# Row numbers in place of rows between the router, the experts and the combine step of a graph layer

## The diff under test

Each node gets two row numbers, n and n + ZR, and `z` is stored at both. The update stage scatters only these 4-byte numbers into `ids_kept`, which the setup stage has filled with numbers of spare rows; the spare rows of `z_kept` are written with zeros in the node stage. The route stage is gone; a short plan of owners and starts is made at the head of the expert stage. There ScalarE's queue loads the 128 row numbers of a tile, GpSimd gathers the rows of `z_kept` by them and later scatters the outputs to the same numbers in `outs_kept`, so that the combine stage reads both outputs in node order with plain DMAs. The expert bias is added by VectorE as it takes the product out of PSUM, from a copy of the biases on all partitions (2 MB). In the combine stage TensorE and GpSimd have no work, ScalarE only takes the square roots, and VectorE does the rest. The edge stage's first 24 gathers are issued in the node stage, behind the last store of the projections; their buffers are kept through the update stage, which uses them for its attention tiles.

```diff
 NE = 16
 FE = 512
 MT = (2 * N + NE * (P - 1)) // P
-DEEP = 4
+DEEP = 8
+BUFS = 4
 SET = 2
-CAP = N + P
-assert MT % DEEP == 0 and NE % SET == 0
+CAP = (N + P - 1) // P * P + P
+SPARE = (NE + BUFS) * P
+ZR = N + SPARE
+IDS = NE * CAP + MT * P
+assert MT % DEEP == 0 and DEEP % BUFS == 0 and NE % SET == 0 and MT == NE * BUFS
 SCALE = float(HD) ** 0.25
...
+                sp.dma_start(d["ids"][0:NE * CAP, :].rearrange("(e j) a -> e (j a)", e=NE), spare_ids[:, :]).then_inc(spare_kept, 16)
+                sp.dma_start(d["ids"][NE * CAP:IDS, :].rearrange("(e j) a -> e (j a)", e=NE), rest_ids[:, :]).then_inc(spare_kept, 16)
...
+                nc.gpsimd.iota(spare_ids[:, :], pattern=[[0, CAP // P], [1, P]], base=N, channel_multiplier=P).then_inc(spare_made, 1)
+                nc.gpsimd.iota(rest_ids[:, :], pattern=[[1, BUFS * P]], base=N + NE * P, channel_multiplier=0).then_inc(spare_made, 1)
...
+                for p in range(2):
+                    pool.wait_ge(p_stored[p], 16 * ((NT + 1 - p) // 2))
+                for slot in range(2 * G):
+                    gather_rows(nc, c, d, ahead["hid"], ahead["rows_in"], slot // G, slot % G)
...
+                sp.wait_ge(acc_cleared, 1)
+                sp.dma_start(d["z"][N:N + SPARE, :].rearrange("(k n) e -> n k e", n=P),
+                             c["acc"][:, 0, 0:D].unsqueeze(1).to_broadcast([P, SPARE // P, D])).then_inc(spare_kept, 16)
                 sp.dma_start(c["bv_all"][:, :], rows(a["bqkv"], P, D, 2 * D)).then_inc(weights_in, 16)
...
+                pe.wait_ge(acc_cleared, 1)
                 for bank in ps_s + [ps_tail]:
-                    nc.tensor.matmul(bank[:, :], c["zeros"][:, 0:P], c["zeros"][:, :], start=True, stop=False, skip_group_check=True)
+                    nc.tensor.matmul(bank[:, :], c["acc"][:, 0, 0:P], c["acc"][:, 0, 0:512], start=True, stop=False, skip_group_check=True)
...
+def gather_rows(nc, c, d, hid, rows_in, q, u):
+    n = G if q < NQ - 1 else GE
+    slot = (q % 2) * G + u
+    for lane in range(LANES):
+        r = edge_rows(n, lane, u)
+        col = q * LANES * G + lane * n + u
+        nc.gpsimd.indirect_dma_start(
+            out=hid[slot][0:r, lane, :], out_offset=None, in_=d["proj"][:, :],
+            in_offset=bass.IndirectOffsetOnAxis(ap=c["src"][0:r, col:col + 1].bitcast(U32), axis=0)).then_inc(rows_in[slot][lane // 2], 16)
...
-            for q in range(NQ):
-                n = G if q < NQ - 1 else GE
-                for u in range(n):
-                    slot = (q % 2) * G + u
+            for q in range(2 if first else 0, NQ):
+                for u in range(G if q < NQ - 1 else GE):
...
-                            out=hid[slot][0:r, lane, :], out_offset=None, in_=d["proj"][:, :],
-                            in_offset=bass.IndirectOffsetOnAxis(ap=c["src"][0:r, col:col + 1].bitcast(U32), axis=0)).then_inc(rows_in[slot][lane // 2], 16)
+                    gather_rows(nc, c, d, hid, rows_in, q, u)
         @block.tensor
...
-                    sp.dma_start(d["z"][f * P:f * P + r, :], z[b][0:r, :]).then_inc(stored[b], 16)
+                    for k in range(2):
+                        sp.dma_start(d["z"][k * ZR + f * P:k * ZR + f * P + r, :], z[b][0:r, :]).then_inc(stored[b], 16)
                     sp.wait_ge(s["xr_ready"], f + 1)
                     sp.dma_start(d["xr"][f * P:f * P + r, :], xr[b][0:r, :]).then_inc(stored[b], 16)
...
                 for e in range(NT):
                     b, r = e % FIN, rows_of(e)
                     pool.wait_ge(s["row_ready"], e + 1)
-                    pool.wait_ge(s["z_ready"], e + 1)
                     for k in range(2):
                         nc.gpsimd.indirect_dma_start(
-                            out=d["rows"][:, :], out_offset=bass.IndirectOffsetOnAxis(ap=row[b][0:r, k:k + 1].bitcast(U32), axis=0),
-                            in_=z[b][0:r, :], in_offset=None).then_inc(placed[b], 16)
+                            out=d["ids"][:, :], out_offset=bass.IndirectOffsetOnAxis(ap=row[b][0:r, k:k + 1].bitcast(U32), axis=0),
+                            in_=id_of[0:r, e, k:k + 1], in_offset=None).then_inc(placed[b], 16)
...
+                sp.dma_start(w["b2_all"][:, :, :].rearrange("n e h -> n (e h)"), rows(a["eb2"], P, NE * D)).then_inc(b2_in, 16)
                 for j in range(NE // SET):
...
+                pe.wait_ge(plan_made, 1)
+                for k in range(2):
+                    last = nc.tensor.matmul(ps_plan[0:1, k * MT:(k + 1) * MT], plan[0:MT, k:k + 1], c["ident"][0:MT, 0:MT], start=True, stop=True)
+                last.then_inc(plan_turned, 1)
+                pe.wait_ge(plan_ready, 1)
                 turn(0, 0, 0)
...
+                    start = act.value_load(c["start"][0:1, bass.ds(t, 1)], min_val=0, max_val=NE * CAP + MT * P - P)
+                    if known(t, DEEP):
+                        act.wait_ge(y_out[p], 16 * i)
+                    act.dma_start(ids[p][:, :], d["ids"][bass.ds(start, P), :]).then_inc(ids_in[p], 16)
+                act.wait_ge(plan_ready, 1)
                 for p in range(DEEP):
-                    load(p, p)
+                    load(p, 0, p)
...
+                    if known(t, 2) and known_before(t, MT - DEEP + 2):
+                        load(*ahead_of(t, i, p, DEEP - 2))
...
+                def take(t, i, p):
+                    e = dve.value_load(c["owner"][0:1, bass.ds(t, 1)], min_val=0, max_val=NE - 1)
                     dve.wait_ge(down_done, t + 1)
-                    if known(t, DEEP):
-                        dve.wait_ge(y_out[p], 16 * i)
-                    nc.vector.tensor_copy(y[p][:, :], ps_y[p][:, :]).then_inc(y_ready, 1)
+                    if known(t, BUFS):
+                        _, i_then, p_then = ahead_of(t, i, p, -BUFS)
+                        dve.wait_ge(y_out[p_then], 16 * (i_then + 1))
+                    nc.vector.tensor_tensor(y[p][:, :].unsqueeze(1), ps_y[p][:, :].unsqueeze(1), w["b2_all"][:, bass.ds(e, 1), :], ALU.add).then_inc(y_ready, 1)
...
+                dve.wait_ge(tables_made, 2)
+                link(nc.vector.tensor_tensor(tiles_i[:, :], c["fill"][:, :], later[:, :], ALU.subtract))
+                link(nc.vector.tensor_scalar(tiles_i[:, :], tiles_i[:, :], P.bit_length() - 1, None, ALU.arith_shift_right))
+                link(nc.vector.tensor_copy(tiles[:, :], tiles_i[:, :]))
...
+                dve.wait_ge(plan_turned, 1)
+                nc.vector.tensor_copy(c["owner"][:, :], ps_plan[0:1, 0:MT])
+                nc.vector.tensor_copy(c["start"][:, :], ps_plan[0:1, MT:2 * MT]).then_inc(plan_ready, 1)
+                nc.vector.tensor_tensor(gap[:, :].unsqueeze(2), c["gate_v"][:, :, 1:2], c["gate_v"][:, :, 0:1], ALU.subtract).then_inc(gap_ready, 1)
+                dve.wait_ge(plan_ready, 1)
                 place(0, 0)
                 copy_zT(0, 0)
+                dve.wait_ge(b2_in, 16)
...
+                def gather(t, i, p):
+                    pool.wait_ge(ids_in[p], 16 * (i + 1))
+                    if known(t, BUFS):
+                        pool.wait_ge(turned, t - BUFS + 1)
+                    carry_wait(pool, c["carrier_pool"])
+                    nc.gpsimd.indirect_dma_start(
+                        out=z[p][:, :], out_offset=None, in_=d["z"][:, :],
+                        in_offset=bass.IndirectOffsetOnAxis(ap=ids[p][:, 0:1].bitcast(U32), axis=0)).then_inc(z_in[p], 16)
+                def scatter(t, i, p):
+                    pool.wait_ge(y_ready, t + 1)
+                    carry_wait(pool, c["carrier_pool"])
+                    nc.gpsimd.indirect_dma_start(
+                        out=d["outs"][:, :], out_offset=bass.IndirectOffsetOnAxis(ap=ids[p][:, 0:1].bitcast(U32), axis=0),
+                        in_=y[p][:, :], in_offset=None).then_inc(y_out[p], 16)
+                for p in range(BUFS - 1):
+                    gather(p, 0, p)
                 def body(t, i, p):
-                    pool.wait_ge(y_ready, t + 1)
-                    pool.dma_start(d["outs"][bass.ds(t * P, P), :], y[p][:, :]).then_inc(y_out[p], 16)
+                    if known_before(t, MT - BUFS + 1):
+                        gather(*ahead_of(t, i, p, BUFS - 1))
+                    scatter(t, i, p)
...
+                def load(j):
+                    q = j % QUEUE
+                    n, r = shape(j)
+                    if j >= QUEUE:
+                        sp.wait_ge(centred, j - QUEUE + 1)
+                    sp.dma_start(o1[q][0:r, 0:n, :], pair_rows(d["outs"], j)).then_inc(outs_in[q], 16)
+                    sp.dma_start(o2[q][0:r, 0:n, :], pair_rows(d["outs"], j, ZR)).then_inc(outs_in[q], 16)
+                    if j >= QUEUE:
+                        sp.wait_ge(res_ready, j - QUEUE + 1)
...
+                dve.wait_ge(gamma_in, 16)
+                for j in range(NJ):
+                    q, p = j % QUEUE, j % 2
+                    n, r = shape(j)
+                    dve.wait_ge(outs_in[q], 32 * (j // QUEUE + 1))
```

(90 more changed lines are left out.)

469 lines of the change are left out of this document (138 added, 331 removed).

## What the kernel has to compute

```python
xn = layernorm(x)
e = relu(concat(xn[src], edge_attr) @ W1 + b1) @ W2 + b2      # per edge, 512 hidden
agg = segment_sum(e, dst) / max(count, 1)                      # per node
y1 = layernorm(relu(concat(xn, agg, u) @ W3 + b3) @ W4 + b4 + xn)
x = x + y1 + linear_attention(xn)                              # 8 heads, second order
z = layernorm(x)
logits = z @ gate_w + gate_b                                   # 16 experts
top_v, top_i = top_k(logits, 2); w = softmax(top_v)
expert = relu(z @ w1[i] + b1[i]) @ w2[i] + b2[i]               # 256 -> 512 -> 256
x = x + layernorm(z + w[0] * expert[top_i[0]] + w[1] * expert[top_i[1]]) * gamma + beta
```

## Where the time went without the edit

| | |
|---|---|
| median of 3 runs | 1716.15 us (1715.3 to 1725.2) |
| profiled execution, its own time | 1710.87 us |
| its span | 1708.9 us |
| setup and node stage | 0 to about 318 us |
| edge stage | 321 to 856 us |
| update stage | 857 to 1326 us |
| route stage | 1335 to 1360 us |
| expert stage | 1361 to 1611 us |
| combine stage | 1618 to 1709 us |
| TensorE busy, 500 to 800 us | 97 to 98% of the time, granted clock 1.00 |
| TensorE busy, 1440 to 1550 us | 100%, granted clock 1.00 |
| TensorE in the combine stage | 65.4 of 99.6 us, granted clock 0.52 |
| first sums of VectorE in the combine stage | start at 1628.05, 1633.70 and 1639.35 us, for two tiles each |
| DMA engines, 1370 to 1440 us | share 0.86, 276 GB/s |
| gather of 128 rows of 1 KB, combine stage | 3.1 us from issue to landing (median) |
| scatter of 128 rows of 1 KB, update stage | 5.9 us (median) |
| plain store of a tile, expert stage | 2.2 us (median) |

### One profiled run, no edit

How to read it: one execution, slowest core, us unless ns; L and a number is a source line. 1 busy time by engine, 2 the same in 40 slices (tenths; PEclk the granted TensorE clock), 3 DMA queues, 4 the chain that set the end, 5 groups by cost and what they waited for, 6 DMA issues and landing times. The chain is left out here.

```text
span 1708.9 us, 26460 instructions
## 1 busy us (share of the span) xinstructions
PE 1528.9 (89%) x7494; PEld 886.4 (52%) x7495; DVE 1081.3 (63%) x2151; ACT 639.5 (37%) x1217; POOL 577.1 (34%) x643
## 2 busy tenths in 40 slices
PE   5899998699999999999869999999996099999686
PEld 3344443233333333333356777777774099999632
DVE  5888888256666666666546687878776534444266
ACT  1232222244444444444424545454542022323232
POOL 3000000377777777777500010101012411111274
PEclk9999999699999999999979999999997599999855
DMA  3222222498887888888566676666641487222154
GB/s 104 72 86 86 88 91 71 177 304 263 265 262 252 260 265 264 264 261 261 181 146 148 143 164 160 165 160 163 161 108 66 140 271 252 71 71 71 62 149 133
DMA packets 161527, 285.37 MB, mean 167 GB/s; under 512 B 28712, under 2 KB 94621, under 8 KB 161453
## 3 DMA queue, kind: packets, MB, share of 16 engines
q1 hardware_dynamic: 109596, 143.96, 30.0%
q0 software_dynamic: 42640, 132.14, 24.6%
q10 hardware_dynamic: 9216, 8.39, 1.6%
HBM read 238.71 MB, written 45.69 MB: 166 GB/s over the span
## 5 line engine op out<-in xcount | busy, mean ns | idle before, releaser
L783 POOL DMA_INDIRECT e_hid<-proj_kept,n_src x416 | 396.0, 952 | 410.7 <-issue 405.3
L798 PE MATMUL e_ps_h<-n_w1b,e_attr 128*128 128x512 f32 x832 | 393.6, 611 | 25.9 <-DVE e_hid L910 14.1
L910 DVE TENSOR_TENSOR e_hid<-e_ps_h,e_hid 128x1024 f32<-128x1024 f32 x207 | 252.6, 1223 | 150.8 <-PE e_ps_h L798 98.0
L942 ACT ACTIVATE e_hid<-e_hid 128x1024 f32<-128x1024 f32 x207 | 218.6, 1056 | 296.7 <-DVE e_hid L910 295.1
L798 PEld LDWEIGHTS e_ps_h<-n_w1b,e_attr 128*128 128x128 f32 x832 | 148.1, 190 | 274.0 <-issue 165.1
L1692 POOL DMA_INDIRECT rows_kept<-u_z,u_row x50 | 50.2, 1003 | 415.9 <-DVE u_row L1603 386.5
L1958 ACT ACTIVATE m_hT<-m_ps_h,w_b 128x128 f32<-128x128 f32 x256 | 73.1, 368 | 197.5 <-PE m_ps_h L1919 197.5
L1919 PEld LDWEIGHTS m_ps_h<-m_zT,m_w_tile 128*128 128x128 f32 x1024 | 125.9, 194 | 4.9 <-DVE m_zT L1986 1.7
L1195 PE MATMUL u_ps_h<-u_xT,v_w 128*128 128x128 f32 (+1 forms) x800 | 125.6, 281 | 2.2 <-issue 1.2
L1919 PE MATMUL m_ps_h<-m_zT,m_w_tile 128*128 128x128 f32 x1024 | 126.6, 277 | 1.0 <-DVE m_zT L1986 1.0
L1928 PE MATMUL m_ps_y<-w_w,m_hT 128*128 x512 | 120.9, 379 | 0.0
(11 more groups left out here) (310 smaller groups left out, 1974.4 us busy)
## 6 DMA issues: line engine op xcount, KB each, us to landing
e_attr<-in_attrT SPq DMA_DIRECT2D x34, 768.0 KB
u_head_b<-qT_kept SPq DMA_DIRECT2D x96, 256.0 KB
w_w<-in_ew SPq DMA_DIRECT2D x32, 512.0 KB, 5.7
u_head_a<-qT_kept SPq DMA_DIRECT2D x48, 256.0 KB
m_z<-rows_kept ACTq DMA_DIRECT2D x64, 128.0 KB, 2.1
outs_kept<-m_y POOLq DMA_DIRECT2D x64, 128.0 KB, 2.2
e_hid<-proj_kept,n_src POOLq DMA_INDIRECT x416, 4.2
proj_kept<-a_proj SPq DMA_DIRECT2D x24, 256.0 KB, 2.0
```

The source lines that it names most:

```text
L783: nc.gpsimd.indirect_dma_start(out=hid[slot][0:r, lane, :], out_offset=None, in_=d["proj"][:, :], in_offset=bass.IndirectOffsetOnAxis(ap=c ...
L798: last = nc.tensor.matmul(ps_h[j][0:r, lane % 2, :], attr[p][:, at:at + r], w1b[:, :], start=True, stop=True)
L910: last = nc.vector.tensor_tensor(hid[slot][:, 2 * j:2 * j + 2, :], ps_h[j][:, :, :], hid[slot][:, 2 * j:2 * j + 2, :], ALU.add)
L942: last = nc.scalar.activation(hid[slot][:, 2 * j:2 * j + 2, :], hid[slot][:, 2 * j:2 * j + 2, :], ACT.Relu)
```

## Expected

TensorE and GpSimd were taken as near their limit in the edge stage, TensorE as full in the expert loop, VectorE as pacing combine. Terms +9, -6, -22, +15, -18 sum to -22: 1694 us, range 1670 to 1722.

## Measured

The edit cost 3.8% of the run time.

The changed kernel took 1782.36 us (median of 4 runs, 1779.29 to 1787.06), the kernel before beside it 1715.72 us (4 runs): ratio 1.038 [1.033, 1.043]. It is slower, outside the range of the prediction. The profiled execution took 1787.06 us, its span is 1784.9 us (before 1708.9), the mean granted clock 0.927 (before 0.936).

The account below looks back on a forecast made before the run.

Parts of the forecast that it names:

- the expert loop, put at +15 us: Expert loop: TensorE full at 3.74 us a tile; gather behind scatter adds about 0.25 us a tile, +15 us.
- The slower way that was named: Gather and scatter latency under weight loads costs over 1 us a tile, zero write delays more: 1735 us; slower 0.12.
- with lighter scatters: Before the routing to experts: lighter scatters counted as part of that stretch's -22 us, with no size of their own.
- Router to experts: forecast -22: Routing to experts: without the route stage a short plan, loads and a gather remain; with lighter scatters before it, -22 us.
- The 14 us that were estimated from landing times: Routing to experts: short plan, load of row numbers, gather and 4 MB of loads remain, about 14 us.
- Node and edge stage: forecast +3: Node stage +9 us for the write of zeros; edge stage -6 us, 10 less inside and 4 more ahead.
- forecast +9: Node stage: 2.6 MB of zeros queued ahead of the last constant load take about 9 us at 276 GB/s.
- forecast 10: Edge stage: taking 24 gathers (30 us) off GpSimd frees little, as TensorE is near its limit; 10 us less inside.
- forecast 4: Ahead of the edge stage: early gathers start near 289.53 us, end near 322 and hold the stage back by 4 us.
- Combine: forecast -18: Combine: VectorE alone needs about 5.0 us a pair against 5.65 before, and starts 5 us earlier: -18 us.

## Review

### Why the prediction was wrong

The forecast was 1694 us (1670 to 1722), 22 less than before; the kernel took 1782.36, 66.6 more (ratio 1.038). In the profiled executions the difference is 76.0 us: the expert loop +64.1, the update stage +31.7, the node stage with the barrier behind it +24.1, the edge stage -14.7, the way from router to experts -7.6, combine -21.6.

**Main cause: the expert loop, put at +15 us, measured +64.1.** The mechanism was named: GpSimd issues the gather of tile t+4 behind the scatter of tile t, which waits for the finished output of tile t, so four buffers form a ring. The prediction compared the path from the copy out of PSUM to the transposes four tiles on (5.5 to 6.5 us) with the 5.3 us that the old loop left for it, and took 0.25 us for each of the 64 tiles. In steady work that path was right: 5.85 us (copy 0.42, 0.82 until the scatter issues, 1.31 for that, 0.30, and 2.99 from the gather's issue to the transposes), 0.27 us a tile more. Two things failed.

First, the rest of the turn of the ring was held constant. When rows come late, TensorE also stops hiding its other latencies: it reads the tile's owner (the number of its expert) into a register behind the transposes, and the second product, the down product, follows them after 0.88 us instead of 0.22. From the transposes of tile t+2 to the copy of tile t it takes 3.01 us instead of 2.15, 0.43 us a tile more. So the turn of two tiles grew from 7.46 to 8.86 us. Behind the first 20 tiles this makes 29 us.

Second, one price was taken for all tiles. The first 20 alone lost 35 us (109.6 instead of 74.9). There the gathers compete with the weight loads and land in 2.7 to 7.2 us instead of 2.8, and TensorE, idle in between, had half its clock for 20 us, where the old loop had the full one.

That it is the order and no load was shown by swapping the two: with the gather of tile t+4 issued ahead of the scatter of tile t, same instructions, the loop took 255.0 us instead of 306.8, the first 20 tiles 87.0, every tile behind them 3.73 us as before the change, and the kernel took 1740.34 us (ratio 1.014 to before). Moving only the register read ahead of the transposes gave 283.8 us, moving both 250.6: these are mostly the same microseconds, since the read costs only where the rows come late. Of the remaining 8 us over the old 242.7 no run tells the cause; they fall in the first tiles.

The slower way that was named (gather and scatter latency of over 1 us a tile under the weight loads, 1735 us) was thus the right one in kind: 1.7 us a tile in the first 20. It was given too small a chance, 0.12 for slower by over 1%, for a comparison in which the need was above the budget already at its low end, 5.5 against 5.3.

**Update stage: not in the sum, measured +31.7.** The step that failed is "with lighter scatters": scatters of 128 numbers of 4 bytes were taken to be cheaper than those of 128 rows of 1 KB, and were even credited with some 4 us of the way to the experts; that they could slow the stage around them was put at nothing. They move 0.02 MB instead of 4.67 in 290 us, and what runs beside them gets slower: a plain 128 KB load lands in 3.9 us instead of 2.2, TensorE is 94% busy instead of 98. Not every packet is slower; 130 of 29,677 are held for over 1 us (16 of 29,799 before), nearly all of them about when a pair of scatters lands. Held back to the end of the stage the same scatters leave it at 458.0 us, against 488.3 with them (488 to 502 in seven kernels that have them in the tiles) and 456.6 before. Neither the second store of `z` (491.8 without), nor the early gathers (491.1 without), nor the shared buffers (488.9 with separate ones) is the cause. It is not the 4 bytes either: the same small scatters to places 512 bytes apart in a spare table gave 462.6 us, scatters of 512-byte rows to the same places 463.7, with 1 and 7 packets over 1 us. What is left is the dense table, in which the numbers of one expert go to neighbouring places, 4 bytes apart; the spare table was also larger and elsewhere, and no run tells these apart. What in the memory or the DMA path makes it dear no run shows. The Trainium skill, "DMA: Bandwidth & Descriptors", section "Why small descriptors are slow (HBM only)", explains the slowness of small transfers by a fixed cost for each packet and each descriptor. By that, 4 bytes would cost like 4 bytes wherever they go; here the measured difference goes by where they go (488.3 against 462.6 us).

**Router to experts: forecast -22, measured -7.6.** The route stage is gone, but what the prediction called a short plan, a load, a gather and weights takes longer in a row. The last transposes of `z` are 12 us before the last scatter of row numbers; from that scatter, issued at 1365.85 us, to the start of the expert stage 12.6 us (its landing and the barrier), 5.7 to the issue of the row numbers' loads, 11.6 from there to the first gather, with 4 MB of weights and biases issued ahead of these small loads, and 4.4 to the first transposes:

```profile
1365.85 1.56 POOL L1741 DMA_INDIRECT ids_kept<-u_id_of,u_row  x1 [0.30 <-issue]
1378.49 0.41 SPq L1751 DMA_DIRECT2D w_w<-in_ew  x1
...
1384.24 12.46 ACTq L1887 DMA_DIRECT2D m_ids<-ids_kept  x8
...
1395.88 1.03 POOL L1994 DMA_INDIRECT m_z<-z_kept,m_ids  x1 [16.31 <-issue]
```

The 14 us that were estimated from landing times became 21.7 from the stage's start, and the rest of the forecast, lighter scatters, gave nothing: from the last one to the next stage it takes 12.6 us, before 10.4. This chain is read from the trace; no run changed it.

**Node and edge stage: forecast +3, measured +9.4.** The first product came 7.7 us later (forecast +9 for the 2.6 MB of zeros ahead of the last constants); with the zeros moved behind them it came at 35.1 us instead of 41.3, so 6 us are theirs. The early gathers saved 14.7 us in the edge stage (forecast 10) and delayed it by 14.6 (forecast 4). They were forecast to start 2 us behind the last projection store of the old trace, at 289.5; they started 7.6 us behind the real one, at 305.9, and then ran 32 us, the last 11 of them after the node stage's last sums, with landing and barrier on top. With the gathers back in the edge stage both terms vanish together (the stage 535.2 us, the way to it 4.9).

**Combine: forecast -18, measured -21.6.** The mechanism is right: VectorE's fused operations took 0.48 us each as before, and it is the only engine on the path. The number owes something to luck. The prediction's own figures, 5.0 instead of 5.65 us for each of 12.5 pairs and a start 5 us earlier, add up to 13 us and not to 18. What measured more is the pace: 5.65 was that of the first pairs, on average the old stage took 5.94 us a pair, and the new one takes 4.69; it starts 4 us earlier.

### What to carry to other kernels

Where a load is issued behind a store of the same engine's queue, the buffers form a ring from the output of one tile to the input of another; add up the whole turn, with all that the waiting engine does behind the wait, and issue the load first if a buffer is free for it. Do not judge small scattered writes by their bytes alone: here a dense table of 4-byte entries, filled beside a stage that lives on DMA, cost 30 us where moving the full rows of 1 KB cost nothing that shows. Measure such a table with its entries spread as well. Work moved ahead of a barrier saves only what it hides under, so look at when its input is ready.

### What the hardware showed unexpectedly

- Beside scatters of 128 x 4 bytes into a dense table 130 of 29,677 packets of the hardware queue take over 1 us in 290 us, together 220 us; packets of 1 KB take 46 ns in the median with and without them, but 66.8 against 53.5 ns on average. The scatters themselves land in 8.8 us, against 6.1 us for places 512 bytes apart and 6.6 us for 512-byte rows.
- GpSimd's issue of an output scatter takes 1.31 us where VectorE's copy of a tile's weights (0.69 us) lies beside it for 0.45 us, 1.22 us where it does for 0.36, and 0.97 to 0.99 us at the end of the loop, where no such copy runs. VectorE's copy of the transposes out of PSUM adds nothing (1.22 us with and without it). The Trainium skill, "GPSIMD Engine Reference", section "Key points", says that GpSimd shares its SBUF interfaces with VectorE and contends with VectorE's instructions in a 2-port mode or with two SBUF inputs. The trace agrees with such a contention; that the copy uses such a mode no run shows.
- A register read of TensorE costs about 0.65 us when it stands behind a wait for rows (0.88 against 0.22 us from transposes to product; 0.27 with the read moved ahead of them), and nothing when the rows are early: with the gather issued first a tile takes 3.73 us wherever the read stands.
